# The last gathers and sums of an 8-expert layer moved into the 16-expert layer behind it

## The diff under test

In moe2, batch 1's gathers and sums are left to the layer behind it: routed1's GpSimd program issues the gathers after the first two rstd values, multiplies the gathered rows by their weights and adds them to x, half a batch at a time. routed1's statistics of chunks 2 and 3 wait for these halves. routed1 moves into the first part; linear attention then begins the second. In both 8-expert layers TensorE ranks batch 0 before it transposes batch 1, and VectorE places batch 0 before it normalises batch 1. In both 16-expert layers, chunk 2's shared unit, statistics, normalisation and transposes come later in the order.

```diff
 class Moe:
     def gpsimd(self, pool):
...
-        for b in range(BATCH):
-            pool.wait_ge(self.stored[b], 16 * len(M_STORES))
-            ...
+        for b in range(BATCH - self.hand_over):
+            self.gather(pool, b)
...
+    def take_over(self, pool, chain, summed):
+        K, S, nc = self.K, self.S, self.K.nc
+        b = BATCH - 1
+        self.gather(pool, b)
+        pool.wait_ge(self.gathered[b], 16 * 2 * M_TILES)
+        pool.wait_ge(S.bias_added, CHUNKS)
+        for half in range(2):
+            x = K.x_chunk(2 * b + half)
+            at = slice(half * CT, (half + 1) * CT)
+            for k in range(2):
+                pairs = K.m_pairs[:, b, k, at, :]
+                chain(nc.gpsimd.tensor_tensor(pairs, pairs, spread(K.m_w[:, b, k, at], D), ALU.mult))
+            for k in range(2):
+                chain.settle()
+                i = nc.gpsimd.tensor_tensor(x, x, K.m_pairs[:, b, k, at, :].rearrange("p t d -> p (t d)"), ALU.add)
+                if k:
+                    i.then_inc(summed, 1)
+                else:
+                    chain(i)
...
     def tensor(self, pe):
-        for c in range(CHUNKS):
-            logits(c)
         pe.wait_ge(S.masks_ready, 1)
         for b in range(BATCH):
+            transposes(2 * b)
+            transposes(2 * b + 1)
+            logits(2 * b)
+            logits(2 * b + 1)
             ranks(b)
...
     def vector(self, dve):
         stats(0)
         stats(1)
         normalise(0)
-        normalise(1)
         residual(0)
         route(0)
+        place(0)
+        normalise(1)
         residual(1)
-        place(0)
         route(1)
         place(1)
...
-        for t in range(M_TILES):
-            combine(1, t)
-        ch.settle()
+        if not self.hand_over:
+            for t in range(M_TILES):
+                combine(1, t)
+            ch.settle()
...
-R_ORDER = ([(0, 0), (1, 0)] + [(0, j) for j in range(1, UNITS)] + [(2, 0)] + [(1, j) for j in range(1, UNITS)] + [(3, 0)]
-           + [(2, j) for j in range(1, UNITS)] + [(3, j) for j in range(1, UNITS)])
+R_ORDER = ([(0, 0), (1, 0)] + [(0, j) for j in range(1, UNITS)] + [(1, j) for j in range(1, 6)] + [(2, 0)]
+           + [(1, j) for j in range(6, UNITS)] + [(3, 0)] + [(2, j) for j in range(1, UNITS)] + [(3, j) for j in range(1, UNITS)])
...
 class Routed:
-    LOGIT_AT, PARTS_AT, TRANSPOSE_AT = {3: 1, 11: 2, 20: 3}, {9: 1, 18: 2, 26: 3}, {6: 2, 15: 3}
-    SHIFT_AT, EXP_AT = {4: 1, 12: 2, 21: 3}, {6: 1, 14: 2, 23: 3}
+    LOGIT_AT, PARTS_AT, TRANSPOSE_AT = {3: 1, 13: 2, 20: 3}, {8: 1, 18: 2, 26: 3}, {12: 2, 15: 3}
+    SHIFT_AT, EXP_AT = {4: 1, 14: 2, 21: 3}, {5: 1, 15: 2, 23: 3}
...
     def gpsimd(self, pool):
         for c in range(CHUNKS):
+            if self.moe and c == CHUNKS // 2:
+                self.moe.take_over(pool, chain, S.summed)
             pool.wait_ge(S.var_ready, c + 1)
...
         def stats(c):
+            if self.moe and c >= 2:
+                dve.wait_ge(S.summed, c - 1)
...
         for n in range(2, len(R_ORDER)):
             hidden(n)
-            if n == 2:
+            if n == 9:
                 stats(2)
-            if n == 3:
+            if n == 11:
                 normalise(2)
-            if n == 9:
+            if n == 12:
                 stats(3)
-            if n == 11:
+            if n == 13:
                 normalise(3)
...
 PARTS = (
-    (lambda K: Moe(K, "moe1"), lambda K: Window(K, "window"), lambda K: Moe(K, "moe2")),
-    (lambda K: Routed(K, "routed1"), lambda K: Linear(K, "linear"), lambda K: Routed(K, "routed2")),
+    (lambda K: Moe(K, "moe1"), lambda K: Window(K, "window"), lambda K: moe_routed(K, "moe2", "routed1")),
+    (lambda K: Linear(K, "linear"), lambda K: Routed(K, "routed2")),
```

More of the change, by code:

```diff
@@ L188, with __init__ @@
             + "".join(f" stored_{b}" for b in range(BATCH)))
-    def __init__(self, K, name):
-        self.K, self.S = K, semaphores(K.sem, name, self.SEMS)
+    def __init__(self, K, name, hand_over=False):
+        self.K, self.S, self.hand_over = K, semaphores(K.sem, name, self.SEMS), hand_over
         S = self.S
@@ L271, in gpsimd, with gather @@
                                                  K.m_rows[:, b * M_TILES + t, :], None).then_inc(self.scattered[b], 16)
-        for b in range(BATCH):
-            pool.wait_ge(self.stored[b], 16 * len(M_STORES))
-            for t in range(M_TILES):
-                for k in range(2):
-                    nc.gpsimd.indirect_dma_start(K.m_pairs[:, b, k, t, :], None, K.d_out[b],
-                                                 bass.IndirectOffsetOnAxis(K.m_pos[:, b, k, t:t + 1], 0)).then_inc(self.gathered[b], 16)
-        K.pool_steps = chain.base + chain.steps
+        for b in range(BATCH - self.hand_over):
+            self.gather(pool, b)
+        K.pool_steps = chain.base + chain.steps
+    def gather(self, pool, b):
+        K, nc = self.K, self.K.nc
+        pool.wait_ge(self.stored[b], 16 * len(M_STORES))
+        for t in range(M_TILES):
+            for k in range(2):
+                nc.gpsimd.indirect_dma_start(K.m_pairs[:, b, k, t, :], None, K.d_out[b],
+                                             bass.IndirectOffsetOnAxis(K.m_pos[:, b, k, t:t + 1], 0)).then_inc(self.gathered[b], 16)
+    def take_over(self, pool, chain, summed):
[10 more added lines that the diff above has]
+                chain(nc.gpsimd.tensor_tensor(pairs, pairs, spread(K.m_w[:, b, k, at], D), ALU.mult))
+            for k in range(2):
+                chain.settle()
[4 more added lines that the diff above has]
+                    chain(i)
     def tensor(self, pe):
@@ L282, in tensor, with transposes @@
         pe.wait_ge(K.s_load["moe"], 16)
-        def logits(c):
-            bank, xT = K.bank[4 * (c % 2)], (K.xnT, K.xn)[c % 2]
+        def transposes(c):
+            bank = K.bank[4 * (c % 2)]
             pe.wait_ge(S.normed_ready, c + 1)
@@ L292, in logits @@
             i.then_inc(S.normed_T_done, 1)
+        def logits(c):
+            xT = (K.xnT, K.xn)[c % 2]
             pe.wait_ge(S.normed_T_ready, c + 1)
@@ L387, in scalar @@
         act.wait_ge(K.s_load["moe"], 16)
[L388 to L393, removed]
-        for b in range(BATCH):
+        for b in range(BATCH):
+            for c in (2 * b, 2 * b + 1):
+                act.wait_ge(S.normed_T_done, c + 1)
+                if c >= 2:
+                    act.wait_ge(S.logit_done, c - 1)
+                nc.scalar.activation((K.xnT, K.xn)[c % 2][:, :], K.bank[4 * (c % 2)], ACT.Identity, scale=K.w.moe_gamma,
+                                     bias=K.w.moe_beta).then_inc(S.normed_T_ready, 1)
             act.wait_ge(S.gap_ready, b + 1)
@@ L450, in normalise @@
             dve.wait_ge(S.rstd_ready, b + 1)
-            for t in range(b * M_TILES, (b + 1) * M_TILES):
-                ch(nc.vector.tensor_scalar(K.m_centred[:, t, :], K.x_tile(t // CT, t % CT), K.m_moments[:, t, 0:1], K.m_rstd[:, t:t + 1],
-                                           ALU.subtract, ALU.mult))
-            ch.settle()
[L455 to L458, removed]
+            for c in (2 * b, 2 * b + 1):
+                for t in range(c * CT, (c + 1) * CT):
+                    ch(nc.vector.tensor_scalar(K.m_centred[:, t, :], K.x_tile(t // CT, t % CT), K.m_moments[:, t, 0:1], K.m_rstd[:, t:t + 1],
+                                               ALU.subtract, ALU.mult))
+                ch.settle()
+                for t in range(c * CT, (c + 1) * CT):
+                    i = nc.vector.tensor_scalar(K.m_rows[:, t, :], K.m_centred[:, t, :], K.m_rstd2[:, t:t + 1], None, ALU.mult)
+                i.then_inc(S.normed_ready, 1)
         def residual(b):
@@ L1075, with __init__ @@
     SEMS = ("dve var_ready rstd_ready normed_ready normed_T_done normed_T_ready sel_ready logit_done logit_copied shifted exp_done"
-            " parts_ready parts_T_done parts_T_copied gate_up_done spread_done silu_ready hidden_ready down_done out_used")
-    LOGIT_AT, PARTS_AT, TRANSPOSE_AT = {3: 1, 11: 2, 20: 3}, {9: 1, 18: 2, 26: 3}, {6: 2, 15: 3}
-    SHIFT_AT, EXP_AT = {4: 1, 12: 2, 21: 3}, {6: 1, 14: 2, 23: 3}
-    def __init__(self, K, name):
-        self.K, self.S = K, semaphores(K.sem, name, self.SEMS)
+            " parts_ready parts_T_done parts_T_copied gate_up_done spread_done silu_ready hidden_ready down_done out_used summed")
+    LOGIT_AT, PARTS_AT, TRANSPOSE_AT = {3: 1, 13: 2, 20: 3}, {8: 1, 18: 2, 26: 3}, {12: 2, 15: 3}
+    SHIFT_AT, EXP_AT = {4: 1, 14: 2, 21: 3}, {5: 1, 15: 2, 23: 3}
+    def __init__(self, K, name, moe=None):
+        self.K, self.S, self.moe = K, semaphores(K.sem, name, self.SEMS), moe
     @staticmethod
@@ L1107, in gpsimd @@
         K, S, nc = self.K, self.S, self.K.nc
+        chain = Chain(pool, K.s_pool)
+        chain.at(K.pool_steps)
         for c in range(CHUNKS):
+            if self.moe and c == CHUNKS // 2:
+                self.moe.take_over(pool, chain, S.summed)
```

(12 more changed lines are left out.)

## What the kernel has to compute

```python
x = x + 0.5 * _L0_ffn_ref(_layernorm(x), ...)     # 8 experts, top 2   ("moe1")
x = x + _L0_attn_ref(_layernorm(x), ...)          # windowed attention
x = x + 0.5 * _L0_ffn_ref(_layernorm(x), ...)     # 8 experts, top 2   ("moe2")
x = x + 0.5 * _L1_ffn_ref(_layernorm(x), ...)     # 16 experts, top 2  ("routed1")
x = x + _L1_attn_ref(_layernorm(x), ...)          # linear attention
x = x + 0.5 * _L1_ffn_ref(_layernorm(x), ...)     # 16 experts, top 2  ("routed2")
...                                               # six more layers

def _L0_ffn_ref(x, gate_w, w1, b1, w2, b2, gamma, beta):
    xn = layernorm(x) * gamma + beta
    w, idx = top_k(softmax(xn @ gate_w), 2); w = w / sum(w)
    cw = sum(w * one_hot(idx))
    h = gelu(xn @ w1[e] + b1[e]); out_e = h @ w2[e] + b2[e]     # every expert e
    return sum_e(cw[e] * out_e) + x

def _L1_ffn_ref(x, Wr, Wg, Wu, Wd, Sg, Su, Sd):
    shared = silu(xf @ Sg) * (xf @ Su) @ Sd
    topk_p, topk_i = top_k(softmax(xf @ Wr), 2)
    routed = sum_e(cw[e] * (silu(xf @ Wg[e]) * (xf @ Wu[e]) @ Wd[e]))
    return routed + shared
```

## Where the time went without the edit

| | us |
|---|---|
| median of 3 runs | 2161.99 (2159.65 to 2162.29) |
| profiled execution, its own time | 2159.89 |
| its span in the profile | 2158.1 |
| busy PE (TensorE matmul) | 1628.1 (75%) |
| busy DVE (VectorE) | 1270.7 (59%) |
| busy ACT (ScalarE) | 892.8 (41%) |
| busy POOL (GpSimd) | 287.0 (13%) |

### One profiled run, no edit

One profiled execution on the slowest core, in us unless ns is written; L12 is line 12 of the kernel. 1 busy time (PEld: TensorE's weight loads), 2 busy tenths in 40 slices (PEclk: granted clock), 3 DMA queues, 4 the chain that ended last, 5 costly groups with the idle time before them and its releaser, 6 DMA issues. The chain is left out here.

```text
span 2158.1 us, 29447 instructions
## 1 busy us (share of the span) xinstructions
PE 1628.1 (75%) x9531; PEld 1037.4 (48%) x9531; DVE 1270.7 (59%) x2831; ACT 892.8 (41%) x1985; POOL 287.0 (13%) x330
## 2 busy tenths in 40 slices
PE   4894899996792994589554696864475698999967
PEld 3893688885692662356333363643343121222224
DVE  5344555555333665356678584767755786878803
ACT  1661244441471323223111273641133286878852
POOL 3323000001523000000000000000002022221220
PEclk9996999996796996579767797987677698999988
DMA  8320000000311000000000000000002222210000
GB/s 338 102 58 20 1 1 1 1 1 0 106 49 39 1 1 0 0 1 1 0 0 0 0 2 1 0 0 0 0 1 73 62 58 67 57 42 2 2 1 20
DMA packets 47120, 59.89 MB, mean 28 GB/s; under 512 B 4688, under 2 KB 41616, under 8 KB 44688
## 3 DMA queue, kind: packets, MB, share of 16 engines
q1 hardware_dynamic: 42896, 49.87, 7.8%
q0 software_dynamic: 4096, 8.40, 1.3%
HBM read 34.33 MB, written 17.63 MB: 24 GB/s over the span
## 5 line engine op out<-in xcount | busy, mean ns | idle before, releaser
L2647 DVE TENSOR_REDUCE scratch<-psum 128x1 f32<-128x1024 f32 x256 | 300.6, 1219 | 82.9 <-PE psum L2470 82.9
L2607 ACT ACTIVATE scratch<-psum 128x512 f32<-128x512 f32 x512 | 273.0, 599 | 66.3 <-PE psum L2498 65.3
L2498 PE MATMUL psum<-w_moe,scratch 75*128 75x512 bf16 x512 | 164.0, 392 | 13.3 <-DMA w_moe<-dense_max 9.5
L141 POOL TENSOR_TENSOR ln_rstd<-ln_var_eps,minus_half 128x4 f32<-128x4 f32 x38 | 39.6, 1042 | 877.0 <-DVE ln_var_eps L132 726.0
L2511 PE MATMUL psum<-scratch 128*32 128x512 f32 x1024 | 139.0, 615 | 0.7 <-ACT scratch L2607 0.7
L159 PE MATMUL psum<-w_const,normed 128*128 128x128 f32 x104 | 25.5, 392 | 144.8 <-DVE normed L1566 99.6
L2498 PEld LDWEIGHTS psum<-w_moe,scratch 75*128 75x128 bf16 x512 | 39.8, 97 | 185.2 <-ACT scratch L2607 128.2
L420 ACT ACTIVATE scratch<-psum,w_moe 128x128 f32<-128x128 f32 x368 | 105.5, 369 | 41.4 <-PE psum L347 41.3
L2469 PE MATMUL psum<-scratch,w_moe 64*128 64x512 bf16 x256 | 91.6, 412 | 23.6 <-DVE scratch L2647 13.0
L850 ACT ACTIVATE scratch<-psum 128x512 f32<-128x512 f32 (+1 forms) x88 | 50.7, 595 | 135.9 <-PE psum L756 82.8
L1009 DVE COPY scratch<-psum 128x512 f32<-128x512 f32 x64 | 44.0, 687 | 104.6 <-PE psum L736 104.5
(11 more groups left out here) (352 smaller groups left out, 3559.6 us busy)
## 6 DMA issues: line engine op xcount, KB each, us to landing
moe_out<-scratch SPq DMA_DIRECT2D x8, 512.0 KB, 3.9
dense_parts<-scratch SPq DMA_DIRECT2D x8, 384.0 KB, 3.7
w_moe<-dense_parts SPq DMA_DIRECT2D x16, 192.0 KB
scratch<-dense_parts SPq DMA_DIRECT2D x16, 192.0 KB
moe_slots<-residual SPq DMA_DIRECT2D x2, 1472.0 KB, 15.2
w_window<-in_window SPq DMA_DIRECT2D x1, 2372.5 KB, 14.2
w_routed<-in_routed SPq DMA_DIRECT2D x1, 2248.0 KB, 18.4
w_moe<-in_moe SPq DMA_DIRECT2D x1, 2133.0 KB, 9.2
```

The source lines that it names most:

```text
L2498: nc.tensor.matmul(K.bank[4 + e % 3], K.e_key[rows, n, h, kt * P:(kt + 1) * P], K.e_query[rows, n, h, half * CHUNK:(half + 1) * CHUNK], st ...
L2607: nc.scalar.activation(K.e_prob[:, g % 2, h, :], K.bank[4 + (QUAD * g + h) % 3], ACT.Exp, scale=E_D ** -0.5)\
L2647: nc.vector.tensor_reduce(K.e_max[:, w % 2, column:column + 1], K.psum[:, 2 * (at % 2) * CHUNK:2 * (at % 2 + 1) * CHUNK], AXX, ALU.max, ne ...
```

## Measured

Run time went down by 1.7%.

| | before | after |
|---|---|---|
| median, us | 2162.14 (2159.65 to 2165.21, 4 runs) | 2125.07 (2121.95 to 2126.19, 4 runs) |
| span of the profile, us | 2158.1 | 2123.5 |
| DVE busy, us | 1270.7 | 1267.5 |
| POOL busy, us | 287.0 | 298.0 |

The ratio is 0.9826, with a 95% interval of 0.9809 to 0.9843: about 37 us less.

A forecast was written before the change was run, and what follows sets the result against it. The prediction took a hand-over between two layers, nothing on TensorE, to bound the kernel around the change. Its terms, -33.6 + 6 - 2 - 9 + 2 = -36.6 us, gave 2125 us, range 2116 to 2136.

The forecast's parts named there:

- The hand-over: Between the second 8-expert layer's last copy and the 16-expert layer's statistics: chunks 0 and 1 start right after the copy, -33.6 us.
- GpSimd's sums are hidden: In the first 16-expert layer: GpSimd's sums end near 698 us, before chunk 2's first use near 704, adding no time.
- The rival: In the first 16-expert layer: late sums stall TensorE at chunk 2 by over 36 us, near 2168 us; chance of slower 0.02.
- The boundary: Behind the 16-expert layer: the part change's 3.75 us return, with about 2 us of linear attention's first ScalarE work, +6.
- A shorter idle time: At the 16-expert layer's start: TensorE idles some 5 us instead of 38, so slow gate-up pairs may run fast, -2 us.
- Ranking batch by batch: In both 8-expert layers: batch 0's scatters come some 7 us earlier, bias sums bound the expert start, -4.5 us each, -9.
- Stalls of TensorE: In both 16-expert layers: normalisation of chunks 2 and 3 sits one or two units ahead of its transposes, +2 us of stalls.

## Afterwards

### Why the prediction came true in its total, and where its terms did not

The kernel went from 2162.14 to 2125.07 us (ratio 0.9826, 0.9809 to 0.9843); 2125 was forecast, with a range of 2116 to 2136. **The main cause is that the last sixteen gathers and their sums no longer stand between two layers.** With them put back in front, and all else of the change kept, the kernel took 0.9972 of the time before instead of 0.9826, and 30.17 us lay between the last expert tile's copy and the next layer's statistics, against 0.21.

- *The hand-over, 33.6 us.* Right: 33.91 us between these two events became 0.21. 29.96 of the 33.70 saved are the gathers and sums, 3.74 the barrier between two parts of the program.
- *GpSimd's sums are hidden.* Right. The prediction had the sums end near 698 and the first reader come near 704, 6 us later (though gathers landing near 686 and eight operations of 1.26 us add up to 696). Measured, the last gather was issued at 682.02, the first half's sum ended at 689.37, the second half's at 694.06, and the first reader came at 700.84 without waiting. With the sums given to VectorE inside the same layer, that layer took only 0.86 us longer, so it matters little that GpSimd makes them. The late reader matters more: with the 16-expert layers in their old order, VectorE waited 7.66 us for the sums and the layer took 9.66 us more.
- *The rival: GpSimd and VectorE hinder each other, the sums come late, and TensorE stalls by more than 36 us.* It did not come about: the reader did not wait, and the layer took 119.77 us instead of 120.04.
- *The boundary comes back with 6 us.* The mechanism was right, the term too large: the stretch from the last sum to linear attention's statistics grew from 1.44 to 4.76 us, 3.32. The prediction added 2 us of ScalarE's first work to a full 3.75, and took nothing off for what had stood between these two events before. Measured, ScalarE started 2.13 us after the last sum's end, its table load and activation took 1.48 us more, and VectorE's statistics followed. At the old boundary VectorE had started only 3.75 us after its last sum; why ScalarE was sooner here no run shows.
- *A shorter idle time may keep TensorE's clock, 2 us.* This step failed. TensorE stood for 4.29 us instead of 37.99, and the granted clock in 660 to 665 us was 0.50 all the same, the lower of the two levels (1.2 GHz); the first gate-up pair took 2.05 us, where it had taken 2.06. The gain was nothing. The Trainium skill, "TensorE: Matmul & The Clock Gate", Part 1, gives 1.2 GHz as the level of an idle array; the trace agrees.
- *Ranking batch by batch, 4.5 us in each 8-expert layer.* This term was oversized: it measured 2.5 us in the first layer and 2.4 in the second. The mechanism was right as far as it went. The scatters started 7.0 us earlier (535.23 against 542.23 us), 6.25 of them counted from the layer's first statistics, and the last bias sum then bounded the expert loop's start. But the prediction left that sum where it was, and it came 2.31 us later, counted in the same way. TensorE's first matmul of the loop had stood 4.82 us behind that sum's end and now stands 0.06 behind it; less the 2.31, 2.45 us are left. The sum came later because VectorE now normalises batch 1 and then stands 3.29 us for its logits, which were ready when it came before. With the old ranking put back in both layers the ratio rose from 0.9826 to 0.9853 (intervals that overlap), and the span by 5.8 us.
- *Stalls of TensorE in the reordered 16-expert layers, +2.* None showed in the time: the first of these layers took 119.77 us instead of 120.04, and the second one 119.99 instead of 121.01.

So the terms that missed lay on both sides. In the profiles the stages sum to -34.6 us, where -36.6 was forecast. The ranking's 9 came out as 4.9, of which a first expert loop longer by 1.39 us hid a part, and the clock's 2 as nothing; boundary and stalls cost about 5 us less than forecast. The total came out because the large term was read off directly. That the small errors cancelled, and that the median lies within 0.1 us of the forecast, is luck.

### What to carry to other kernels

When a layer ends in a long tail of gathers, ask which half of the next layer needs their result. If only a later part reads it, issue the gathers beside that layer and move the first reader back by as many units as the tail lasts; the engine that makes the sums (0.86 us here) matters less than the place of that reader in the order (9.66 us). When work is moved ahead to start a transfer sooner, recount the chain that it displaces: here scatters that started 6.25 us sooner made the expert loop start only 2.45 us sooner, because the chain of bias sums then bounded it, and that chain had grown by 2.31 us.

### What the runs showed of the hardware

TensorE's granted clock was down at 0.50 in 660 to 665 us of the changed kernel, where TensorE stood for 4.29 us (658.41 to 662.70), just as after 37.99 us in the kernel before. It was back at 0.98 in 670 to 675 us, with TensorE at work since 662.70; the waits of 0.69 us at 671.29 and 0.81 us at 674.08 did not bring it down. So the long stalls here cost more than their own length: with the 16-expert layers in their old order TensorE waited 7.16 us in the middle of one, its next two gate-up pairs took 1.92 and 1.91 us instead of 1.02, and 2.34 us came on top of the wait.

These are windows of the changed kernel around its hand-over, and of the run in the old order around that wait; columns: stretch, length, TensorE's busy time and instructions, granted clock, DMA share, GB/s:

```profile
655.00:660.00 5.00, 2.85 (x24) 0.99 0.08 21
660.00:665.00 5.00, 1.55 (x7) 0.50 0.32 87
665.00:670.00 5.00, 5.00 (x12) 0.50 0.17 44
670.00:675.00 5.00, 3.50 (x11) 0.98 0.20 51
```

```profile
680.00:685.00 5.00, 3.54 (x18) 1.00 0.17 52
685.00:690.00 5.00, 0.64 (x6) 0.73 0.00 0
690.00:695.00 5.00, 2.20 (x4) 0.50 0.00 0
695.00:700.00 5.00, 5.00 (x17) 0.74 0.00 2
```

One small VectorE operation was stretched beside GpSimd's sums (timeline of the changed kernel, 684 to 694 us):

```profile
687.28 0.82 DVE L1308 TENSOR_TENSOR scratch<-scratch 128x64 f32<-128x64 f32 x1
```

It took 0.22 us in the run whose sums were on VectorE. In the run with the old ranking two such operations took 0.42 and 0.84 us beside GpSimd's products and sums. Each of the three ended within 0.1 us of the end of a GpSimd operation. A fourth, at 690.20 us of the changed kernel, took only 0.25 us, though GpSimd's products ran from 689.32 to 691.36; there one product ended and the next began. The Trainium skill, "SBUF — State Buffer", section "SBUF: two separate sides", says that a VectorE operation with two SBUF inputs and a GpSimd operation that reads SBUF take turns on a shared port pair, each for a whole instruction; the three stretched rows fit that, and no run here tests it. Eight such GpSimd operations did not show in the layer's length (119.77 us, against 120.04 before).
